# A state-space scan on eight cores: filler matmuls ahead of a wait, added as zeros to the running sum

### What does this kernel compute?

```python
def _ssm_layer(x, A_log, Dp, W_dbc, W_dt, b_dt):
    A = -jnp.exp(A_log)
    dbc = jnp.einsum('ble,ce->blc', x, W_dbc)
    delta, Bm, Cm = jnp.split(dbc, [DT_RANK, DT_RANK + N_STATE], axis=-1)
    delta = jax.nn.softplus(jnp.einsum('blr,er->ble', delta, W_dt) + b_dt)
    dA = jnp.exp(delta[..., None] * A)
    dBx = (delta * x)[..., None] * Bm[:, :, None, :]
    ...
    _, hs = jax.lax.associative_scan(combine, (dA, dBx), axis=1)   # h = dA * h + dBx
    y = jnp.einsum('blen,bln->ble', hs, Cm)
    return y + Dp * x
```

### What does the change do?

The two fillers of 256 columns in `spread` go. In their place `spread_delta` and `spread_dx` begin with four fillers of 128 columns, ahead of their waits. They multiply zeros (64 columns of weights instead of 128) and add to the half of `y_sum` in which the sum of the group now being added stands. They are left out while that group has no unit added yet (`added > gr.start` is false).

```diff
-BUSY_SPREADS, SPARE = range(30, TOTAL - 8), 256
+BUSY_SPREADS, SPARE = range(30, TOTAL - 8), 128
...
                 def spread(u, t, at):
                     gr, j = PLACE[u]
-                    if u in BUSY_SPREADS:
-                        for _ in range(2):
-                            pe.matmul(work[:, at + 2 * BANK - SPARE:at + 2 * BANK], idle[:, 0:128], idle[:, 0:SPARE], start=True, stop=True)
                     for s, k in enumerate(gr.pairs(j)):
...
+                def busy_beside(u):
+
+                    gr = PLACE[added][0]
+                    if u in BUSY_SPREADS and added > gr.start:
+                        for _ in range(4):
+                            pe.matmul(y_sum[gr.own, gr.i % 2, 0:SPARE], idle[:, 0:64], idle[:, 0:SPARE], start=False, stop=False)
+
                 def spread_delta(u):
+                    busy_beside(u)
                     if u >= 2:
                         pe.wait_ge(scanned, u - 1)
...
                 def spread_dx(u):
+                    busy_beside(u)
                     if u:
                         pe.wait_ge(dbx_ready, dve_units(u))
...
+                added = 0
                 pe.wait_ge(idle_ready, 1)
...
-                added = 0
                 for u in range(total):
```

### Where does the old version spend its time?

How to read it: one execution, slowest core, us unless ns; L and a number is a source line. 1 busy time by engine, 2 the same in 40 slices (tenths; PEclk the granted TensorE clock), 3 DMA queues, 4 the chain that set the end, 5 groups by cost and what they waited for, 6 DMA issues and landing times. The chain is left out here.

```text
span 500.9 us, 6740 instructions; the slowest of 8 cores (494.1 to 500.9 us)
## 1 busy us (share of the span) xinstructions
PE 407.6 (81%) x2499; PEld 202.4 (40%) x2499; DVE 365.8 (73%) x498; ACT 206.4 (41%) x444; POOL 244.8 (49%) x176
## 2 busy tenths in 40 slices
PE   8878877788877888788969887988979832998896
PEld 3522211233323334344535654446455521655442
DVE  5698899997878999778999999855546320554543
ACT  4333343335234334455534635355534220564441
POOL 3468889998767998657836636511101000101000
PEclk9988898899899999999989989999999975999999
DMA  6279751010014110101000000000000630000000
GB/s 166 52 154 317 257 187 32 31 63 0 9 34 112 33 56 7 30 17 48 2 15 2 1 15 1 1 1 1 2 0 1 87 78 16 2 1 1 1 0 9
DMA packets 12302, 23.09 MB, mean 46 GB/s; under 512 B 2582, under 2 KB 8430, under 8 KB 12270
## 3 DMA queue, kind: packets, MB, share of 16 engines
q1 hardware_dynamic: 12270, 22.66, 16.6%
HBM read 18.72 MB, written 1.92 MB: 41 GB/s over the span
## 5 line engine op out<-in xcount | busy, mean ns | idle before, releaser
L243 POOL TENSOR_TENSOR ssm_weighed<-ssm_state,ssm_c_rep 128x750 f32<-128x750 f32 (+1 forms) x111 | 192.2, 1741 | 77.3 <-DVE ssm_state L646 76.2
L646 DVE TENSOR_TENSOR_SCAN ssm_state<-work,ssm_dbx 128x750 f32<-128x750 f32 (+1 forms) x92 | 156.2, 1708 | 18.2 <-ACT work L592 18.0
L592 ACT ACTIVATE work<-work,a_neg 128x750 f32<-128x750 f32 (+2 forms) x192 | 107.5, 597 | 120.3 <-PE work L351 111.3
L351 PE MATMUL work<-ssm_stack,ssm_weights 128*128 128x512 bf16 (+7 forms) x546 | 99.2, 289 | 18.9 <-DVE ssm_state L646 12.1
L425 PE MATMUL ysum<-ssm_weighed,ssm_weights 128*32 128x187 f32 (+1 forms) x640 | 98.3, 422 | 0.0
L629 DVE TENSOR_TENSOR ssm_dbx<-work,ssm_b_rep 128x750 f32<-128x750 f32 (+1 forms) x92 | 84.3, 916 | 8.6 <-PE work L361 5.3
L347 PE MATMUL work<-ssm_idle 128*128 128x256 bf16 x266 | 52.9, 281 | 35.7 <-DVE ssm_state L646 23.0
L351 PEld LDWEIGHTS work<-ssm_stack,ssm_weights 128*128 128x128 bf16 x546 | 47.5, 100 | 54.6 <-DVE ssm_state L646 25.5
L425 PEld LDWEIGHTS ysum<-ssm_weighed,ssm_weights 128*32 128x32 f32 x640 | 33.5, 113 | 42.7 <-issue 32.3
L347 PEld LDWEIGHTS work<-ssm_idle 128*128 128x128 bf16 x266 | 17.5, 98 | 79.3 <-DVE ssm_state L646 51.5
L1447 DVE TENSOR_TENSOR post_weighed<-post_g,banks 128x374 f32<-128x374 f32 x48 | 24.8, 543 | 18.3 <-PE banks L1295 11.4
(11 more groups left out here) (189 smaller groups left out, 396.1 us busy)
## 6 DMA issues: line engine op xcount, KB each, us to landing
post_weights<-post_w SPq DMA_DIRECT2D x7, 957.5 KB, 9.2
ssm_rows_in<-dx_rows SPq DMA_DIRECT2D x28, 187.5 KB, 3.7
ssm_rows_in<-dx_rows SPq DMA_DIRECT2D x24, 93.8 KB, 2.7
skew<-padded SPq DMA_DIRECT2D x3, 376.0 KB, 7.6
ssm_stack<-ssm_part SPq DMA_DIRECT2D x12, 93.8 KB, 2.1
ssm_weights<-ssm_w SPq DMA_DIRECT2D x1, 995.0 KB, 8.5
post_weights<-post_w SPq DMA_DIRECT2D x1, 958.0 KB, 7.9
shifted<-skew SPq DMA_DIRECT2D x4, 184.1 KB
```

The lines of the kernel that those rows point to most:

```text
L243: return eng.tensor_tensor(segments(weighed[u % PAST][:, 0:gr.width], gr), segments(state[u % RING][:, 0:gr.width], gr), repeated(c_rep, g ...
L351: mm = pe.matmul(work[:, at + s * gr.L + a + first:at + s * gr.L + b], selector[:, 128 * (k % 16):128 * (k % 16) + 128], stack[gr.i % 2][k ...
L592: op = act.activation(later, later, ACT.Exp, scale=a_neg[:, PAIRS * gr.layer + k:PAIRS * gr.layer + k + 1])
L646: dve.tensor_tensor_scan(state[u % RING][:, 0:gr.width], work[:, at:at + gr.width], source[:, 0:gr.width], 0.0, ALU.mult, ALU.add).then_in ...
```

### How fast was the old version?

| | |
|---|---|
| time, two runs | 503.99, 502.46 us; median 503.22 |
| profiled execution | 503.34 us, span of its slowest core (core 6) 500.9 us |
| spans of the 8 cores | 494.1 to 500.9 us |
| mean granted TensorE clock of the cores | 0.935 to 0.962 of full |
| busy on core 6: PE, DVE, ACT, POOL | 407.6, 365.8, 206.4, 244.8 us |
| PE filler L347 | 266 matmuls, 94.8 to 299.1 us of the span |

### What happened to the run time?

The edit cost 0.64% of the run time.

The changed kernel takes 507.18 us (median of 34 runs, 504.53 to 510.29), the kernel before, in 33 runs beside it, 503.65 us. The ratio is 1.0064, with a 95% interval of 1.0046 to 1.0081: slower by 0.6%, where 502.2 us was forecast. The profiled execution took 506.01 us.

What follows compares the result with a forecast made beforehand. VectorE was taken to bound the kernel where the fillers stand. From 503.2 us, 1.5 us gained on the refills' delay and 0.5 us lost to the clock gave 502.2 us, within 497.0 to 508.0 in 8 cases of 10.

Steps and rivals of the forecast that it cites:

- term for the clock: Between the end of one group's sum and the next's first addition, missing fillers, also narrower, lower the clock: 0.5 us lost.
- The columns streamed stay 512 for each refill.: In the fillers at each refill: the same 512 columns as before, though they use half the array's columns; no time given.
- A refill's delay of 0.23 us goes: Fillers now stand between buffer release and refill; on 15 paths where VectorE waits, 3.5 us at most, about 1.5 us counted.
- The gaps, held to be what would lower the clock: Fillers fall away at group changes, just where the clock already falls; part of the 0.5 us put against the gain.
- The other side: Shorter, narrower fillers no longer hold the clock; two or three more stretches lose 4.6 us each, about 514 us; chance 0.08.

### Why was the prediction wrong?

The main cause of the slowdown is the fillers' width, 64 columns of the array instead of 128, and in the changed kernel it tells mostly together with the gaps. With four narrow fillers behind the wait, and none left out, the kernel took 1.0183 of before (1.0155 to 1.0211); with four of full width at the same place it took 1.0009 (0.9975 to 1.0043). The changed kernel, narrow fillers in front of the wait and left out at the start of each group, took 1.0064 (1.0046 to 1.0081). With those gaps filled by the old wide pairs it took 1.0018 (0.9995 to 1.0041), and the old wide fillers with the same gaps took 1.0007 (0.9983 to 1.0032). What wide fillers would do in front of the wait was not measured.

The step of the prediction that failed is its term for the clock: 0.5 us for narrow fillers and gaps together. The runs show about 0.0183 x 503.65 = 9.2 us for the narrow fillers at the old place and (1.0064 - 1.0018) x 503.65 = 2.3 us for the gaps beside narrow fillers, against (1.0183 - 1.0018) x 503.65 = 8.3 us that came back when the fillers stood in front of the wait and wide ones filled the gaps (1.5 us was forecast for the move). Together that is 3.2 us, the measured 0.64%.

- **"The columns streamed stay 512 for each refill."** True, but the price of the fillers was judged by their columns, and the change of width had none. It costs time of its own: from filler set to filler set 0.77 us instead of 0.55 at full clock, 0.11 on either side of the spread, with three narrow matmuls taking as long as four (0.34 us from fillers to spread), and no more than before with four wide ones (0.24 us, where the old pair took 0.23). The Trainium skill says under TensorEngine Tiling (Array Packing), Key Properties, that a change of the tiling mode drains TensorE. By that rule each step between 128 and 64 columns waits for the matmuls in flight. The trace agrees in so far as there is a pause of 0.11 us at either step; that it is a drain, no run shows.

- **The clock, put at 0.5 us.** The mechanism was named, the size was far off. After VectorE has kept TensorE waiting at a change of groups, the clock falls to 1.2 GHz on most cores of both kernels; on a core that passes it at nearly the same time in both, the window of 5 us from 206 us had 0.72 before and 0.50 after, and the next 1.00 and 0.89, with VectorE busy 4.43 us before and 2.75 after. Wide fillers with gaps can give the same 0.50 and 0.89. Narrow fillers without gaps gave a low of some 18 us, on seven of eight cores, and 0.821 as the mean clock from 180 to 230 us, where the kernel before had 0.955. Over 34 runs of the changed kernel the cores' mean clock was 0.943, and that of the core with the lowest 0.929; 23 runs of the kernel before had 0.947 and 0.935. A straight line through span against clock falls by 325 us per unit of clock over all cores of the changed kernel's runs, and by 205 over those of the kernel before, so 0.006 of clock on the slowest-clocked core is worth some 1.2 to 2.0 us of the 507.18 - 503.65 = 3.5 that were lost. That is an estimate. It does not say whether narrow matmuls count for less with the clock or whether the pauses around them do; the runs don't separate the two.

- **"A refill's delay of 0.23 us goes", worth 1.5 us.** It isn't known whether this step held. The same narrow fillers cost 1.0183 behind the wait and 1.0064 in front of it, 6.0 us less, but the second kernel has gaps too; with the gaps filled it is 1.0018, 8.3 us less, but some fillers are then wide. Either is several times the forecast. The delay itself can hardly be the whole reason: in the long low TensorE was busy 5.00 of 5 us, and by the program its work comes in the same order wherever the wait stands. What the profiles show is a shorter low, 0.917 and 0.96 at 180 to 230 us in place of 0.821. Why the place should shorten it stays open.

- **The gaps, held to be what would lower the clock.** With the wide fillers they cost no time that can be measured (1.0007). With narrow ones they seem to cost some 0.5%: filled, they gave 1.0018 with the cores' mean clock at 0.949 in place of 0.943. Three of the changed kernel's cores have a dip (0.83 at 105 to 115 us) that no core had with the gaps filled, nor with the same gaps beside wide fillers. So this fear was right in part, and its price too small.

- **The other side, 514 us because "shorter, narrower fillers no longer hold the clock".** This is the direction in which it went, by a third of its size. Narrow fillers behind the wait took 514.59 us, but that is luck: the forecast counted two or three more stretches like 120 to 140 us, and what came was one stretch, from about 210 us on, that lasted some 18 us. It had been given 8 chances in 100 to be worth over 2%. The range, 497.0 to 508.0, held 507.18; the forecast of a small gain did not hold.

More filler does not cure it. With eight narrow ones in front of the wait the mean clock rose to 0.959, above that of the kernel before, and the time to 1.0168: a set of 0.56 us no longer fits into the wait, and VectorE waited 13 times for the spread, and 20 for the decay, on the core where it had been 2 and 11 before the change.

### What carries over to other kernels?

Give a filler matmul the same array width as the work around it; if there is room only for a narrow one, expect to pay at each change of width, and compare start to start, not durations. A filler in front of a wait has to fit into that wait, also at half clock, where a narrow set took 0.57 us instead of 0.34; eight narrow ones, 0.56 us at full clock, no longer did. When a change alters shape, place and coverage at once, price each alone, and also in pairs: the narrow shape alone cost 1.8%, and the gaps nothing beside wide fillers but about 0.5% beside narrow ones. And compare all cores, as two extreme ones make a difference look larger than it is.

### What did the runs show of the hardware that was not expected?

- A set of narrow (64-column) bf16 matmuls between full-width ones took 0.11 us more before it and 0.11 us more after it at full clock than a full-width set, whether it was of three or four matmuls (0.34 us from its start to the next full-width matmul); four full-width matmuls of 128 columns, each with its own weight load, took no longer than two of 256: 0.24 and 0.23 us.
- TensorE can be busy in every microsecond of the profile and stay at 1.2 GHz: 5.00 of 5.00 us busy in the three windows from 211 to 226 us on core 0 of the kernel with narrow fillers behind the wait, at a clock of 0.50. A core of that kernel on which the clock recovered early ran as fast as the cores of the kernel before, 496.1 us.
- The same number of filler columns did not give the same clock: with 512 in every refill, the mean clock at 180 to 230 us was 0.821 with narrow fillers and 0.94 with four wide ones, both behind the wait (one profiled execution of eight cores each).
